# Second attention of a two-attention, two-expert-layer kernel: late tiles projected in two separate steps, each output one step sooner, the last router and gate pair ahead of the last values

## The chip, the cores and the metric

The kernel runs on 8 cores of one Trainium2 chip. Each core works on its own 512 tokens and writes its own part of the output; the cores do not speak to each other. The metric is the device time of the slowest core in microseconds (us). TensorE (PE) multiplies matrices, VectorE (DVE), ScalarE (ACT) and GpSimd (POOL) do elementwise work, SyncE (SP) issues most transfers. Each engine has its own queue, in the order in which the program writes it, and waits at semaphores.

## The reference, cut to what matters

```
x = x + attn_a(layernorm(x))     # grouped attention, 16 heads, groups of 32 tokens
x = x + ffn(layernorm(x))        # 8 experts, every expert on every token, gated by a router
x = x + attn_b(layernorm(x))     # below
x = x + ffn(layernorm(x))        # the same weights again
...
def attn_b(x):                   # 16 query heads, 4 key/value heads, head size 16
    q, k, v = heads(x @ Wq + bq), heads(x @ Wkv + bkv)
    q, k = rope(q), rope(k)      # t * cos + rotate_half(t) * sin
    # each query sees the first 16 tokens and the last 64 up to itself
    attn = softmax(mask(q @ k.T / 4))
    return (attn @ v) @ Wo + bo
```

## The kernel before, in words

A core holds 5 tiles of 128 tokens: tile 0 is what its own tokens look back on, tiles 1 to 4 are its own. The program writes four stages one behind the other into each engine's queue: `attention_a`, `experts` (prefix f1), `attend_b` (prefix at, with `ProjectionB`, prefix ab) and `experts` again (f2). No scheduler moves anything: the order of the calls in each engine's function is the order of its queue.

**The first expert stage** handles tiles 0 to 2 in 16 steps, then tiles 3 and 4 in 16 steps. A step `s` on TensorE is `pair` (the gate and up products of half an expert, L914), then `down` (the product back of an earlier half). Every product is made of three passes over high and low parts. In the first 16 steps low-rank corrections are added into six weight pieces: TensorE makes them in `pe_low_rank`, VectorE adds them in `dve_merge` (L444), one piece a step at steps 2, 3, 5, 6, 8 and 9, out of the two banks `misc_ps` in turn. `router_b`, the router of tiles 3 and 4, reuses these banks: at step 9 TensorE transposes the first half of the normalised tokens into bank 0 (`pe_transposes(0)`, L241), at step 10 the second half into bank 1. Ahead of the first of them it waits for all six merges (`low_added`).

**The second attention** works in eight units: four own tiles `i`, two halves `j` of the heads, `u = 2*i + j`. Tiles 3 and 4 are "late": the expert stage finishes them last, so their normalising, projection (`pe_project`, L1332), rotation (`dve_cos`, L1342 and L1345; `pool_sin`, L1357; `dve_rotate`, L1369 for the queries, L1373 for the keys), split of the keys into high and low parts (`act_hi`, `pool_lo`), transposition (`pe_transpose_k`) and copy (`act_kT`) are done inside this stage. Their units are 4 to 7.

For a unit the chain is this. ScalarE and GpSimd split the queries (`split_hi` L1491, `split_lo` L1481), TensorE transposes them, ScalarE saves them (`save_qT` L1595) and copies the keys of the window (`window` L1512); TensorE makes the scores (`scores`: mask L1747, products L1754); VectorE finds the maximum and subtracts it (L1661, L1671); ScalarE takes the exponential (`exps` L1609); VectorE sums and takes the reciprocal (L1682, L1687); GpSimd multiplies (`normalize` L1568); TensorE transposes (`transpose_p` L1767), ScalarE saves (`save_pT` L1603), TensorE weighs the values (`weigh_values` L1790). After both halves of a tile VectorE saves the result (`save_yT` L1695), TensorE multiplies by the output weights (`output` L1803, L1805), VectorE adds to `x` (`residual` L1701).

The units overlap. Every engine has a `step(u)`: TensorE makes the scores of unit u+2, weighs the values of u-1, transposes the queries of u+3 and the probabilities of u; the others follow. `scores(u)` waits for `keys_ready` of its own unit, that is for `window` of unit u. `r_sum`, the reciprocal, is one buffer, so the reciprocal of a unit waits until GpSimd has used the last one.

At the end of the stage the router of tiles 1 and 2 (L198 to L277) and the first gate and up pair of f2 stand among the last units' work; GpSimd then needs 5.3 us for the router's masks (L338 to L353).

```
def step(i, j):                                   # ScalarE, before
    u = i * U + j
    if has(u, 3): save_qT(u + 3, 1 - j)
    ...
    save_pT(u, j)
    ...
    if u >= 1 and has(u, 4): split_hi(act, i + 2, j, u + 4)
    if u >= 1 and has(u, 3): exps(u + 2)
    if has(u, 4): window(act, i + 2, j, u + 4)
```

Of the kernel before, what the change touches and what calls it, by code (L numbers as in the profile page):

```python
# [15 lines left out]
P = 128  # L16
# [839 lines left out]
def experts(nc, keep, t, spans, banks, blocks, routers, before, out=None, attn_b=None, io=None, pieces=None, tail=None, clear=()):  # L856
# [191 lines left out]
    def vector(dve):  # L1048
# [36 lines left out]
        for b in range(len(blocks)):  # L1085
            cols = columns(b)
            late = (5 if pieces else 2) if b == 0 else 0
            for s in range(S):
# [16 lines left out]
                elif s == 1:  # L1105
# [38 lines left out]
    def tensor(pe):  # L1144
# [19 lines left out]
        for b in range(len(blocks)):  # L1164
            late = (5 if pieces else 2) if b == 0 else 0
            for s in range(S):
                n = b * S + s
                if n:
                    pair(pe, n)
                if n == 2 and blocks[0][1]:  # L1170

                    pe.wait_ge(pad_set, 2 * MIDS)
# [6 lines left out]
                if b < LAST:  # L1179
# [242 lines left out]
def attend_b(nc, keep, t, spans, proj, router, before, first_pair):  # L1422
# [19 lines left out]
    r_sum = t.sb("r_sum", [P, N])  # L1442
# [94 lines left out]

    def sync(sp):
# [24 lines left out]
    def gpsimd(pool):  # L1563
        def normalize(u):
            s = u % RING

            pool.wait_ge(r_ready, u + 1)
            pool.tensor_tensor(probs[s][:], probs[s][:], r_sum[:].unsqueeze(2).to_broadcast([P, N, KEYS]),  # L1568
                               ALU.mult).then_inc(p_ready, 1)
# [11 lines left out]
        proj.pool_sin(late_a)  # L1581
        normalize(0)
        split_lo(pool, 1, 1, 3)
        proj.pool_sin(late_b)
        proj.pool_lo(late_a)
        run(step)
        router.pool_scale()

    def scalar(act):
# [21 lines left out]
        def step(i, j):  # L1611
# [3 lines left out]
            if u == 0:  # L1615
                proj.act_kT(late_a)
                split_hi(act, U, 0, 2 * U)
                exps(U)
                proj.act_hi(late_b)
# [16 lines left out]
        save_qT(1, 1)  # L1636
        meta_and_window(act, 1)
# [4 lines left out]
        split_hi(act, 1, 1, 3)  # L1642
# [3 lines left out]
        proj.act_hi(late_a)  # L1646
        window(act, 1, 1, 3)
        run(step)
        act.activation(keep["warmed"][:], keep["idle"][:, 0:1], ACT.Silu)
        router.act_hi(0)  # L1650
        router.act_logits()

    def vector(dve):
# [21 lines left out]
        def sum_up(u):  # L1675
# [8 lines left out]
            if u >= 1:  # L1684

                dve.wait_ge(p_ready, u)
            dve.reciprocal(r_sum[:], sums[:]).then_inc(r_ready, 1)  # L1687

        def save_yT(i):

            dve.wait_ge(o_ready, i * U + U)
            if i >= 1:

                dve.wait_ge(wo_ready, i)
            dve.tensor_copy(yT[:].rearrange("p r c t -> p c r t"),  # L1695
                            yT_ps[:, 0:YW].rearrange("p (c r t) -> p c r t", r=RH, t=CHUNK)).then_inc(yT_saved, 1)

        def residual(i):

            dve.wait_ge(wo_ready, i + 1)  # L1700
            dve.tensor_tensor(x_sb[:, FIRST_OWN + i, :], x_sb[:, FIRST_OWN + i, :], wo_ps[:, 0:D], ALU.add).then_inc(x_added, 1)  # L1701

        def step(i, j):
# [3 lines left out]
            if j == 1 and i >= 2:  # L1707
                residual(i - 2)
# [3 lines left out]
            if u == 0:  # L1712
                proj.dve_rotate(late_b)
            if has(u, 1):
                sum_up(u + 1)

# [4 lines left out]
        proj.dve_cos(late_a)  # L1721
        sum_up(0)
        find_max(1)
        subtract(1)
        proj.dve_cos(late_b)
        proj.dve_rotate(late_a)
        run(step)

        dve.wait_ge(x_added, router.n)
        router.dve_statistics()  # L1730
        router.dve_normalize()
        residual(OWN_TILES - 2)
# [317 lines left out]
```

## Time and profile before

| | |
|---|---|
| median of 2 runs | 295.77 us (294.81 and 296.72) |
| profiled execution, its own time | 295.65 us |
| span of its slowest core, from first to last instruction | 293.8 us |
| spans of the 8 cores | 287.9 to 293.8 us |
| busy, slowest core | PE 263.9, DVE 177.5, ACT 119.5, POOL 88.5 us |
| chain that ended last, by engine | PE 71%, DVE 14%, issue 5%, ACT 3%, POOL 3% |

The profile is of one execution on the slowest core; all its times count from that core's first instruction. The second attention lies between 162 and 214 us on this clock. The time of the execution is 1.85 us more than the span, and lies inside the two runs' spread. "PEclk" is the granted clock of TensorE: 1.00 is 2.4 GHz, 0.50 is 1.2 GHz. An idle time behind an instruction names what ended it.

### The profile page before, as it was taken

Reading aid. Unit: us, or ns where it says so; the run is one execution under the profiler, and the core shown is the slowest. Engines: PE = TensorE matmul, PEld = TensorE weight load, DVE = VectorE, ACT = ScalarE, POOL = GpSimd, SP = SyncE. Lnnn points to the kernel's source line nnn. Section 1 sums busy time; section 2 is a strip of 40 time slices with the busy share of each in tenths; the row PEclk is TensorE's granted clock in tenths of the full one; section 3 lists DMA queues with packets and bytes.
Section 4 is the critical chain, followed back from the end, with each engine's and each line's share of the span. In section 5 each row is a group of like instructions: output and inputs, shape, how many; then the busy total and the mean of one; then the engine's idle time right before and its main releaser. Section 6 shows DMA issues by size and latency. Waiting matters only on the chain.

```text
span 293.8 us, 7305 instructions; the slowest of 8 cores (287.9 to 293.8 us)
## 1 busy us (share of the span) xinstructions
PE 263.9 (90%) x2847; PEld 229.3 (78%) x2847; DVE 177.5 (60%) x456; ACT 119.5 (41%) x310; POOL 88.5 (30%) x169
## 2 busy tenths in 40 slices
PE   8889786799999799999999777997898999999992
PEld 3446565689899799999999445776688999999992
DVE  4418536726877364785656699578457655765552
ACT  3367430414333233423345726775542344333330
POOL 1396823106312111411225175465332005000000
PEclk9999976569999799999999797899999999999998
DMA  7996600005000000000003002000000000000001
GB/s 180 243 309 237 211 13 2 4 3 171 0 2 1 0 2 0 2 0 3 0 3 58 13 0 56 0 3 3 2 0 2 0 2 0 19 21 3 0 0 36
DMA packets 8017, 11.80 MB, mean 40 GB/s; under 512 B 1165, under 2 KB 3886, under 8 KB 7984
## 3 DMA queue, kind: packets, MB, share of 16 engines
q1 hardware_dynamic: 7260, 11.22, 13.1%
q8 instruction: 22, 0.36, 0.5%
q10 hardware_dynamic: 724, 0.13, 0.2%
q14 instruction: 11, 0.09, 0.1%
HBM read 9.90 MB, written 0.52 MB: 35 GB/s over the span
## 4 chain that ended last, share of the span: by engine, by line
PE 71%; DVE 14%; issue 5%; ACT 3%; POOL 3%; DMA 2%; DVEq 0%; POOLq 0%; ACTq 0%
PE f_gate_ps L914 15%; PE f_out_ps L914 15%; PE f_up_ps L914 15%; PE aa_qkv_ps L769 5%; PE f_misc_ps L1332 2%; PE at_yT_ps L1790 2%; PE aa_s_ps L784 2%; PE at_pT_ps L1767 2%; DMA keep_x<-in_x 2%; PE aa_att_ps L797 1%; ACT at_probsT L1603 1%; DVE f_up_ps L1093 1%; DVE keep_x L1077 1%; PE aa_att_ps L806 1%; DVE at_neg_max L1661 1%
## 5 line engine op out<-in xcount | busy, mean ns | idle before, releaser
L1019 ACT CAST f_mid_hi<-f_up_ps 128x256 fp32r<-128x256 f32 (+1 forms) x64 | 25.2, 393 | 68.1 <-DVE f_up_ps L1093 68.1
L1093 DVE TENSOR_TENSOR f_up_ps<-f_up_ps,f_silu 128x256 f32<-128x256 f32 (+1 forms) x64 | 29.1, 455 | 32.0 <-PE f_up_ps L914 30.6
L914 PE MATMUL f_out_ps<-keep_w_hi,f_mid_hi 128*128 128x256 f32 x144 | 41.4, 287 | 2.5 <-DVE f_mid_lo L1108 2.0
L1108 DVE TENSOR_TENSOR f_mid_lo<-f_up_ps,f_mid_hi 128x256 fp32r<-128x256 f32 (+1 forms) x64 | 28.6, 447 | 24.5 <-ACT f_mid_hi L1019 24.4
L1014 ACT ACTIVATE f_silu<-f_gate_ps 128x256 f32<-128x256 f32 (+1 forms) x64 | 25.9, 404 | 40.1 <-PE f_gate_ps L914 39.9
L421 POOL TENSOR_TENSOR keep_w_lo<-aa_stage,keep_w_hi 128x512 fp32r<-128x512 f32 x24 | 30.0, 1278 | 37.3 <-ACT keep_w_hi L416 37.3
L914 PE MATMUL f_out_ps<-keep_w_lo,f_mid_hi 128*128 128x256 f32 x144 | 40.6, 282 | 0.0
L914 PE MATMUL f_out_ps<-keep_w_hi,f_mid_lo 128*128 128x256 f32 x144 | 40.3, 280 | 0.0
L1077 DVE SCALAR_TENSOR_TENSOR keep_x<-f_out_ps,keep_w_fin,keep_x 128x256 f32<-128x256 f32 x72 | 33.6, 475 | 2.4 <-issue 1.8
L914 PEld LDWEIGHTS f_out_ps<-keep_w_hi,f_mid_hi 128*128 128x128 f32 x144 | 27.2, 189 | 4.2 <-DVE f_mid_lo L1108 3.9
L914 PEld LDWEIGHTS f_out_ps<-keep_w_lo,f_mid_hi 128*128 128x128 f32 x144 | 27.1, 188 | 0.0
L914 PEld LDWEIGHTS f_out_ps<-keep_w_hi,f_mid_lo 128*128 128x128 f32 x144 | 27.1, 188 | 0.0
L914 PE MATMUL f_gate_ps<-keep_xT_hi,keep_w_hi 128*128 128x352 f32 (+1 forms) x64 | 21.0, 329 | 0.0
L914 PE MATMUL f_gate_ps<-keep_xT_lo,keep_w_hi 128*128 128x352 f32 (+1 forms) x64 | 20.1, 313 | 0.0
L914 PE MATMUL f_up_ps<-keep_xT_hi,keep_w_hi 128*128 128x352 f32 (+1 forms) x64 | 20.1, 313 | 0.0
L914 PE MATMUL f_up_ps<-keep_xT_lo,keep_w_hi 128*128 128x352 f32 (+1 forms) x64 | 20.0, 312 | 0.0
L914 PE MATMUL f_gate_ps<-keep_xT_hi,keep_w_lo 128*128 128x352 f32 (+1 forms) x64 | 20.0, 312 | 0.0
L914 PE MATMUL f_up_ps<-keep_xT_hi,keep_w_lo 128*128 128x352 f32 (+1 forms) x64 | 19.9, 310 | 0.0
L914 PE MATMUL f_gate_ps<-f_xT_hi,keep_w_hi 128*128 128x256 f32 x64 | 19.3, 301 | 0.0
L914 PE MATMUL f_up_ps<-f_xT_hi,keep_w_lo 128*128 128x256 f32 x64 | 18.2, 284 | 0.0
L914 PE MATMUL f_up_ps<-f_xT_hi,keep_w_hi 128*128 128x256 f32 x64 | 18.1, 283 | 0.0
L914 PE MATMUL f_gate_ps<-f_xT_lo,keep_w_hi 128*128 128x256 f32 x64 | 18.1, 283 | 0.0
(216 smaller groups left out, 622.5 us busy)
## 6 DMA issues: line engine op xcount, KB each, us to landing
aa_stage<-in_pieces SPq DMA_DIRECT2D x8, 768.0 KB, 10.0
aa_wa<-in_wa SPq DMA_DIRECT2D x1, 768.0 KB, 7.3
out<-keep_x SPq DMA_DIRECT2D x4, 128.0 KB, 1.9
keep_x<-in_x SPq DMA_DIRECT2D x1, 384.0 KB, 4.6
aa_lowA<-in_lowA SPq DMA_DIRECT2D x1, 384.0 KB, 16.9
aa_lowB<-in_lowB SPq DMA_DIRECT2D x1, 384.0 KB, 15.0
ab_w<-in_wb SPq DMA_DIRECT2D x1, 384.0 KB, 3.5
at_vw<-ab_v SPq DMA_DIRECT2D x4, 96.0 KB, 2.7
```

The costliest lines, as they stand in the source:

```text
L421: pool.tensor_tensor(self.keep["w_lo"][:, p, :], self.place(p)[:, 0, :], self.keep["w_hi"][:, p, :].bitcast(F32), ALU.subtract).then_inc(s ...
L769: ins = pe.matmul(o, xT[:, c, a:a + P], wa[:, s, c, :], start=False, stop=(c == DC - 1))
L784: ins = pe.matmul(s_ps[s][g, c * w:(c + 1) * w], qT[g, c, :], kT[g, c].rearrange("p h j -> p (h j)"), start=False, stop=(c == PAIRS - 1))
L914: ins = pe.matmul(out_ap, a, b, start=(n == 1), stop=(n == 3 * len(pairs)))
L1014: act.activation(silu[k][:, cols], gate_ps[k][:, cols], ACT.Silu).then_inc(silu_done, 1)
L1019: act.copy(mid_hi[s % MIDS][:, cols], up_ps[k][:, cols]).then_inc(hi_done, 1)
L1077: ins = dve.scalar_tensor_tensor(xs, out_ps[half][:, k, :], w, xs, ALU.mult, ALU.add)
L1093: dve.tensor_tensor(up_ps[k][:, cols], up_ps[k][:, cols], silu[k][:, cols], ALU.mult).then_inc(mid_done, 1)
L1108: dve.tensor_tensor(mid_lo[s % MIDS][:, cols], up_ps[k][:, cols], mid_hi[s % MIDS][:, cols].bitcast(F32), ALU.subtract).then_inc(lo_done, 1)
L1332: ins = pe.matmul(self.qkv_ps[:, 0:QKV_B], self.xT[i % 2][:, c, :], self.w[:, c, :], start=(c == 0), stop=(c == DC - 1))
L1767: ins = pe.transpose(pT_ps[0:KEYS, n * P:(n + 1) * P], probs[s][:, n, :], ident[:])
L1790: ins = pe.matmul(yT_ps[q:q + VPAD, c * w:(c + 1) * w], vw[0:KEYS, i, c, j * M + m, :], probsT[j][0:KEYS, m * CHUNKS + c, half * w:(half + ...
```

## The change

Five things are moved; almost no work is added or taken away (one more buffer for `r_sum`).

1. In the first expert stage `router_b.pe_transposes(0)` waits for five merges instead of six, and `pe_transposes(1)`, a step later, for the sixth.
2. The two late tiles are taken one by one. Before, both are projected ahead of step 0 and rotated by step 0. Now tile 3 is projected behind the scores of unit 1, turned in step 0 and transposed in step 1; tile 4 is projected in step 1, turned there, and transposed in step 3.
3. On ScalarE `exps(u + 2)` now stands ahead of `save_pT(u)`, and `window` copies the keys of unit u+3 at the end of step u, where it was u+4.
4. `output(i)` is written in one go in an odd step, and `residual` follows in the same step; before, its two halves stood in two steps and the residual a step later.
5. At the end the last router, its logits and the first pair of f2 come ahead of `weigh_values(7)`, and the last tile's `save_yT`, `output` and `residual` are written into the first steps of f2 (`pe_rest`, `dve_rest`).

TensorE, first expert stage, steps 9 and 10, around the second pair of transposes of router tokens into `misc_ps`. Before:

```order
L914 MATMUL f_out_ps<-keep_w_hi,f_mid_hi_160 128x256
L914 MATMUL f_out_ps<-keep_w_lo,f_mid_hi_160 128x256
L914 MATMUL f_out_ps<-keep_w_hi,f_mid_lo_164 128x256
L241 MATMUL f_misc_ps<-keep_ident,f_xn 128x128 x2
L914 MATMUL f_gate_ps<-keep_xT_hi,keep_w_hi 128x352 [waits f1_silu_done]
L914 MATMUL f_gate_ps<-keep_xT_lo,keep_w_hi 128x352
L914 MATMUL f_gate_ps<-keep_xT_hi,keep_w_lo 128x352
```

After:

```order
L914 MATMUL f_out_ps<-keep_w_hi,f_mid_hi_160 128x256
L914 MATMUL f_out_ps<-keep_w_lo,f_mid_hi_160 128x256
L914 MATMUL f_out_ps<-keep_w_hi,f_mid_lo_164 128x256
L241 MATMUL f_misc_ps<-keep_ident,f_xn 128x128 [waits aa_low_added]
L241 MATMUL f_misc_ps<-keep_ident,f_xn 128x128
L914 MATMUL f_gate_ps<-keep_xT_hi,keep_w_hi 128x352 [waits f1_silu_done]
L914 MATMUL f_gate_ps<-keep_xT_lo,keep_w_hi 128x352
```

The second pair carries a wait of its own now; the first pair, 26 rows earlier, keeps its wait but asks for five merges.

ScalarE, second attention, steps 2 and 3 (`at_qT` is saved queries, `at_probs` the exponential, `at_probsT` saved probabilities, `at_q_parts` split queries, `at_keys` the window's keys). Before:

```order
L1595 CAST at_qT_175<-at_qT_ps 128x4x4x32 [waits at_s_ready,at_qT_ready]
L1603 COPY at_probsT_186<-at_pT_ps 112x1024 [waits at_o_ready,at_pT_ready]
L1491 CAST at_q_parts_172<-ab_q 128x8x32 [waits at_qT_ready,ab_rot_done]
L1609 ACTIVATE at_probs_184<-at_probs_184 128x896 [waits at_shift_ready]
L1512 CAST at_keys_176<-ab_kT 128x96 [waits at_s_ready,ab_kT_saved]
L1512 CAST at_keys_176<-ab_kT 128x96 x3
L1595 CAST at_qT_174<-at_qT_ps 128x4x4x32 [waits at_s_ready,at_qT_ready]
L1603 COPY at_probsT_187<-at_pT_ps 112x1024 [waits at_o_ready,at_pT_ready]
```

After:

```order
L1633 CAST at_qT_175<-at_qT_ps 128x4x4x32 [waits at_s_ready,at_qT_ready]
L1647 ACTIVATE at_probs_185<-at_probs_185 128x896 [waits at_shift_ready]
L1641 COPY at_probsT_187<-at_pT_ps 112x1024 [waits at_o_ready,at_pT_ready]
L1495 CAST at_q_parts_172<-ab_q 128x8x32 [waits at_qT_ready,ab_rot_done]
L1516 CAST at_keys_177<-ab_kT 128x96 [waits at_s_ready,ab_kT_saved]
L1516 CAST at_keys_177<-ab_kT 128x96 x3
L1633 CAST at_qT_174<-at_qT_ps 128x4x4x32 [waits at_s_ready,at_qT_ready]
L1647 ACTIVATE at_probs_186<-at_probs_186 128x896 [waits at_shift_ready]
```

The exponential stands second, ahead of the saved probabilities, and the keys behind both are those of one unit earlier: before, `at_keys_176` of unit 6; now `at_keys_177` of unit 5.

VectorE, second attention, from the first sum to the key rotation of step 1 (`ab_qkv`, `ab_by_cos`, `ab_q`, `ab_k_rot`: bias, cosine, query and key rotation of a late tile). Before:

```order
L1682 TENSOR_REDUCE at_sums<-at_probs_182 128x8 [waits at_e_ready]
L1687 RECIPROCAL at_r_sum<-at_sums 128x8 [waits at_sum_ready]
L1661 TENSOR_REDUCE at_neg_max<-at_s_ps 128x4 [waits at_s_ready] x2
L1671 TENSOR_TENSOR at_probs_184<-at_s_ps,at_neg_max 128x448 [waits at_max_ready] x2
L1342 TENSOR_TENSOR ab_qkv_148<-f_misc_ps,ab_bias 128x384 [waits ab_v_done,ab_qkv_ready]
L1345 TENSOR_TENSOR ab_by_cos_150<-ab_qkv_148,ab_rope 128x320 [waits ab_qkv_saved]
L1369 TENSOR_TENSOR ab_q<-ab_by_cos_151,ab_by_sin_153 128x256 [waits ab_sin_done,ab_cos_done]
L1373 TENSOR_TENSOR ab_k_rot<-ab_by_cos_151,ab_by_sin_153 128x64 [waits ab_lo_done]
L1661 TENSOR_REDUCE at_neg_max<-at_s_ps 128x4 [waits at_s_ready] x2
L1671 TENSOR_TENSOR at_probs_185<-at_s_ps,at_neg_max 128x448 [waits at_max_ready] x2
L1369 TENSOR_TENSOR ab_q<-ab_by_cos_150,ab_by_sin_152 128x256 [waits ab_sin_done,ab_cos_done]
L1373 TENSOR_TENSOR ab_k_rot<-ab_by_cos_150,ab_by_sin_152 128x64 [waits ab_lo_done]
```

After:

```order
L1717 TENSOR_REDUCE at_sums<-at_probs_183 128x8 [waits at_e_ready]
L1722 RECIPROCAL at_r_sum_180<-at_sums 128x8 [waits at_sum_ready]
L1346 TENSOR_TENSOR ab_qkv_149<-f_misc_ps,ab_bias 128x384 [waits ab_v_done,ab_qkv_ready]
L1349 TENSOR_TENSOR ab_by_cos_151<-ab_qkv_149,ab_rope 128x320 [waits ab_qkv_saved]
L1696 TENSOR_REDUCE at_neg_max<-at_s_ps 128x4 [waits at_s_ready] x2
L1706 TENSOR_TENSOR at_probs_186<-at_s_ps,at_neg_max 128x448 [waits at_max_ready] x2
L1717 TENSOR_REDUCE at_sums<-at_probs_185 128x8 [waits at_r_ready,at_e_ready]
L1722 RECIPROCAL at_r_sum_181<-at_sums 128x8 [waits at_sum_ready]
L1373 TENSOR_TENSOR ab_q<-ab_by_cos_151,ab_by_sin_153 128x256 [waits ab_sin_done,ab_cos_done]
L1377 TENSOR_TENSOR ab_k_rot<-ab_by_cos_151,ab_by_sin_153 128x64 [waits ab_lo_done]
L1696 TENSOR_REDUCE at_neg_max<-at_s_ps 128x4 [waits at_s_ready] x2
L1706 TENSOR_TENSOR at_probs_183<-at_s_ps,at_neg_max 128x448 [waits at_max_ready,at_pT_ready]
```

The rotation of a late tile now comes straight behind a reciprocal, and the cosine of the second late tile has gone to step 1.

The diff, cut:

```
 # experts, vector
+                if n < 2:
+                    before["dve_rest"][n](dve)
...
 # experts, tensor
+                if n == 1:
+                    before["pe_rest"](pe)
...
-                    if pieces and s == 4 + late:
-                        pe.wait_ge(pieces.low_added, MERGED)
+                    if pieces and s in (4 + late, 5 + late):
+                        pe.wait_ge(pieces.low_added, MERGED - 1 + s - (4 + late))
...
 # attend_b
-    r_sum = t.sb("r_sum", [P, N])
+    r_sum = [t.sb(f"r_sum{s}", [P, N]) for s in range(2)]
...
+    def output(i):
+        ...
+        pe.matmul(wo_ps[:, 0:D], proj.ones[:], proj.bo[:], start=True, stop=False)
+        pe.wait_ge(yT_saved, i + 1)
+        for half in range(2):
+            ins = pe.matmul(wo_ps[:, 0:D], yT[:, half].rearrange("p c t -> p (c t)"), proj.wo[:, half, :],
+                            start=False, stop=(half == 1))
+        ins.then_inc(wo_ready, 1)
+
+    def last_residual(dve):
+        residual(OWN_TILES - 1)
+        dve.wait_ge(x_added, OWN_TILES)
...
 # GpSimd's step
-            if u == 0:
-                split_lo(pool, U, 0, 2 * U)
-                proj.pool_lo(late_b)
+            if u < 2:
+                proj.pool_sin((late_a, late_b)[u])
             if has(u, 1):
                 normalize(u + 1)
-            if u >= 1 and has(u, 4):
+            if has(u, 4):
                 split_lo(pool, i + 2, j, u + 4)
+            if u < 2:
+                proj.pool_lo((late_a, late_b)[u])
+            if u == NU - 3:
+                router.pool_scale()
...
 # ScalarE's step
-            if u >= 1 and u + 2 == NU - 1:
+            if has(u, 2):
                 exps(u + 2)
             save_pT(u, j)
+            if u < 2:
+                proj.act_hi((late_a, late_b)[u])
+            if has(u, 4):
+                split_hi(act, i + 2, j, u + 4)
             if u == 1:
+                proj.act_kT(late_a)
+            if u == 3:
                 proj.act_kT(late_b)
-            if u >= 1 and has(u, 4):
-                split_hi(act, i + 2, j, u + 4)
             if u >= 1 and has(u, 3):
-                exps(u + 2)
-            if has(u, 4):
-                window(act, i + 2, j, u + 4)
+                window(act, *divmod(u + 3, U), u + 3)
...
 # TensorE's step
+            if j == 1 and i >= 1:
+                output(i - 1)
             if u == 1:
+                proj.pe_transpose_k(late_a)
+            if u == 3:
                 proj.pe_transpose_k(late_b)
...
+            if u == 1:
+                proj.pe_project(late_b)
             if has(u, 1):
                 transpose_p(u)
...
 # TensorE's end of the stage
-        weigh_values(NU - 1)
-        output(OWN_TILES - 2, 1)
-        ...
         router.pe_logits()
         first_pair(pe)
         router.pe_logits_back()
+        weigh_values(NU - 1)
```

## Rows read from the trace of the kernel before

**Rows 1.** Stretches of the second attention: length, then busy time by engine, PEclk.
```profile
176.20:179.60 3.40, 1.96 (x14) 0.91 (x12) 3.40 (x7) 3.37 (x11) 1.63 (x5) 1.00 0.23 49
189.00:203.00 14.00, 12.62 (x172) 10.00 (x170) 12.29 (x24) 10.14 (x21) 6.74 (x7) 1.00 0.01 4
203.00:210.00 7.00, 4.95 (x84) 4.26 (x85) 3.92 (x11) 3.07 (x4) 4.26 (x4) 1.00 0.00 0
```

**Rows 2.** Timeline of the first expert stage: start, length, instruction, idle before.
```profile
96.64 0.67 DVE L444 TENSOR_TENSOR aa_stage<-aa_stage,f_misc_ps 128x512 f32<-128x512 f32 x1
97.37 0.44 PE L241 MATMUL f_misc_ps<-keep_ident,f_xn 128*128 128x128 f32 x2 [2.02 <-DVE aa_stage L444]
...
102.56 0.38 PE L241 MATMUL f_misc_ps<-keep_ident,f_xn 128*128 128x128 f32 x2
...
105.43 0.32 PE L914 MATMUL f_gate_ps<-keep_xT_hi,keep_w_hi 128*128 128x352 f32 x1
```

**Rows 3.** One microsecond behind that wait, by engine.
```profile
98.00:99.00 1.00, 1.00 (x5) 1.00 (x4) 0.00 (x0) 0.00 (x0) 0.00 (x0) 0.50 0.00 0
```

**Rows 4.** Timeline: scores of units 4 and 7.
```profile
186.13 0.79 PE L1754 MATMUL at_s_ps<-at_keys,at_qT 64*128 64x112 f32 x8
...
199.02 0.65 PE L1754 MATMUL at_s_ps<-at_keys,at_qT 64*128 64x112 f32 x8
```

**Rows 5.** Timeline of one steady step, by engine: ScalarE, then TensorE and VectorE.
```profile
194.62 1.01 ACT L1603 COPY at_probsT<-at_pT_ps 112x1024 f32<-112x1024 f32 x1 [0.29 <-PE at_pT_ps L1767]
195.53 0.41 ACT L1491 CAST at_q_parts<-ab_q 128x256 fp32r<-128x256 f32 x1
195.83 0.95 ACT L1609 ACTIVATE at_probs<-at_probs 128x896 f32<-128x896 f32 x1
196.69 0.78 ACT L1512 CAST at_keys<-ab_kT 128x96 fp32r<-128x96 f32 x4
...
194.89 0.66 PE L1754 MATMUL at_s_ps<-at_keys,at_qT 64*128 64x112 f32 x8
195.58 1.16 DVE L1661 TENSOR_REDUCE at_neg_max<-at_s_ps 128x4 f32<-128x448 f32 x2 [1.51 <-PE at_s_ps L1754]
196.65 1.15 DVE L1671 TENSOR_TENSOR at_probs<-at_s_ps,at_neg_max 128x448 f32<-128x448 f32 x2
```

**Rows 6.** Groups by line in the steady steps: count, busy us, mean ns.
```profile
L1568 POOL TENSOR_TENSOR at_probs<-at_probs,at_r_sum 128x896 f32<-128x896 f32 x4 | 6.7, 1683 | 8.3 <-DVE at_r_sum L1687 8.3
L1790 PE MATMUL at_yT_ps<-at_probsT,at_vw 112*32 112x64 f32 x160 | 5.4, 220 | 1.8 <-ACT at_probsT L1603 1.5 <-DVE at_yT L1695 0.2
L1682 DVE TENSOR_REDUCE at_sums<-at_probs 128x8 f32<-128x896 f32 x5 | 5.4, 1076 | 0.1
...
L1805 PE MATMUL at_wo_ps<-ab_wo,at_yT 128*128 128x256 f32 x7 | 2.4, 409 | 0.0
...
L1687 DVE RECIPROCAL at_r_sum<-at_sums 128x8 f32<-128x8 f32 x4 | 0.8, 203 | 0.1
```

**Rows 7.** Timeline: rotations on VectorE beside GpSimd's work.
```profile
174.49 1.18 POOL L1357 TENSOR_TENSOR ab_by_sin<-ab_qkv,ab_rope 128x320 f32<-128x320 f32 x1
174.85 1.10 DVE L1369 TENSOR_TENSOR ab_q<-ab_by_cos,ab_by_sin 128x256 f32<-128x256 f32 x1
...
178.15 0.41 DVE L1369 TENSOR_TENSOR ab_q<-ab_by_cos,ab_by_sin 128x256 f32<-128x256 f32 x1
```

**Rows 8.** Timeline: the two late projections, and a split of late keys.
```profile
166.74 2.77 PE L1332 MATMUL f_misc_ps<-ab_w,ab_xT 128*128 128x384 f32 x4
...
170.40 1.56 PE L1332 MATMUL f_misc_ps<-ab_w,ab_xT 128*128 128x384 f32 x4
...
176.51 0.59 POOL L1389 TENSOR_TENSOR ab_k_parts<-ab_k_rot,ab_k_parts 128x64 fp32r<-128x64 f32 x2 [0.34 <-ACT ab_k_parts L1382]
```

**Rows 9.** Timeline: first gate matmul of the last stage, and its last wait.
```profile
214.43 0.28 PE L914 MATMUL f_gate_ps<-keep_xT_hi,keep_w_hi 128*128 128x256 f32 x1
...
225.43 0.39 PE L914 MATMUL f_out_ps<-keep_w_hi,f_mid_hi 128*128 128x256 f32 x1 [1.20 <-DVE f_mid_lo L1108]
```

More of the change, by code:

```diff
@@ L1636, in scalar @@
         save_qT(1, 1)
+        split_hi(act, 1, 1, 3)
         meta_and_window(act, 1)
@@ L1683, in sum_up @@
             dve.wait_ge(sum_ready, u + 1)
[L1684 to L1701, printed above, removed]
+            if u >= 2:
+                dve.wait_ge(p_ready, u - 1)
+            dve.reciprocal(r_sum[u % 2][:], sums[:]).then_inc(r_ready, 1)
         def step(i, j):
@@ L1706, in step @@
                 save_yT(i - 1)
-            if j == 1 and i >= 2:
-                residual(i - 2)
+            if u == 0:
+                proj.dve_cos(late_a)
             if has(u, 2):
@@ L1711, in step @@
                 subtract(u + 2)
-            if u == 0:
-                proj.dve_rotate(late_b)
+            if u == 1:
+                proj.dve_cos(late_b)
             if has(u, 1):
                 sum_up(u + 1)
+            if u < 2:
+                proj.dve_rotate((late_a, late_b)[u])
+            if u == NU - 2:
+                router.dve_normalize()
+            if u == NU - 1:
+                router.dve_lo(0)
+            if j == 1 and i >= 1:
+                residual(i - 1)
+            if u == NU - 3:
+                dve.wait_ge(x_added, router.n)
+                router.dve_statistics()
         find_max(0)
@@ L1720, in vector @@
         subtract(0)
-        proj.dve_cos(late_a)
-        sum_up(0)
         find_max(1)
         subtract(1)
-        proj.dve_cos(late_b)
-        proj.dve_rotate(late_a)
+        sum_up(0)
         run(step)
[L1729 to L1732, printed above, removed]
-        save_yT(OWN_TILES - 1)
-        router.dve_lo(0)
-        residual(OWN_TILES - 1)
     def tensor(pe):
@@ L1793, in weigh_values @@
             ins.then_inc(o_ready, 1)
-        def output(i, half):
-            if half == 0:
-                if i == 0:
-                    pe.wait_ge(proj.qkv_saved, TILES)
-                else:
-                    pe.wait_ge(x_added, i)
-                pe.matmul(wo_ps[:, 0:D], proj.ones[:], proj.bo[:], start=True, stop=False)
-                pe.wait_ge(yT_saved, i + 1)
-            ins = pe.matmul(wo_ps[:, 0:D], yT[:, half].rearrange("p c t -> p (c t)"), proj.wo[:, half, :],
-                            start=False, stop=(half == 1))
-            if half:
-                ins.then_inc(wo_ready, 1)
         def step(i, j):
@@ L1835, in tensor @@
         proj.pe_transpose_x(late_b)
+        scores(1, 1, True)
         proj.pe_project(late_a)
-        scores(1, 1, True)
-        proj.pe_project(late_b)
         run(step)
-        weigh_values(NU - 1)
-        output(OWN_TILES - 2, 1)
-        pe.wait_ge(proj.kT_saved, TILES)
-        router.pe_transposes(0)
-        output(OWN_TILES - 1, 0)
-        output(OWN_TILES - 1, 1)
         router.pe_logits()
@@ L1849, in tensor @@
         router.pe_logits_back()
+        weigh_values(NU - 1)
     return (sync, gpsimd, scalar, vector, tensor), Head(head_pe, head_act, head_pool), dict(
[L1852 removed]
+        shift_ready=shift_ready, pT_saved=pT_saved, qT_saved=qT_saved, yT_saved=yT_saved, x_added=x_added,
+        pe_rest=lambda pe: output(OWN_TILES - 1), dve_rest=(lambda dve: save_yT(OWN_TILES - 1), last_residual))
 def build(nc, io, out):
```

53 lines of the change are left out of this document (29 added, 24 removed).

## The prediction

> **What bounds the kernel now.** I read the spans first, then busy time by stretch, then the timeline of each place that the change touches, and the waits there. The expert stages are bound by TensorE, which is busy almost without a gap. The second attention, 162 to 214 us, is not bound by one engine: in its steady steps TensorE and VectorE are each busy for some 12.5 of 14 us, and in the stretch around the late tiles TensorE for 1.96 of 3.40 [rows 1]. There a chain that goes round from engine to engine sets the time, so an order that lengthens this chain costs more than any engine's load shows. In the first expert stage there is one plain gap: TensorE waits 2.02 us for the sixth merge, which ends at 97.31 [rows 2], though the bank it wants was free with the fifth, a step earlier, and behind the gap the granted clock is 0.50, that is 1.2 GHz [rows 3].
>
> All times below are on the trace's clock of before, whose execution took 295.65 us, 0.12 under the median of the runs shown, which is nothing beside what follows. From no change a measurement of this kernel can tell about 2%, here 5.9 us.
>
> **First expert stage: -3.6 us.** The first transposes need only bank 0, and the last merge into bank 0 is the fifth, so the wait of 2.02 us goes. From 97.37 to the next transposes at 102.56 lie 5.19 us. At full clock the step behind, 102.56 to 105.43, takes 2.87 for 18 matmuls instead of 24 [rows 2]; six more at 0.12 each (a pair of gate and up, 12 of them, takes 1.5 at the stage's end) make 3.6. So the clock gives back 1.6, and the sum is 3.6. What is late next: the second transposes come behind a pair and a double `down`, at 99.0, 1.7 after the sixth merge; the last weight piece, one step on, moves with the same step. The rest of the stage is TensorE's and moves up whole. Bounds: 2.0, if the clock falls all the same, to 3.7.
>
> **Second attention up to the scores of unit 4: +5.3 us.** Here I walk. ScalarE splits unit 3 ahead of unit 1's keys, which holds the first scores by 0.3. The scores of unit 1 now come ahead of the projections, so their subtraction ends at 170.9 and not at 173.9, and the scores of unit 2 start at 171.3, 3 us earlier than before. Then the late tile comes in between. Tile 3 is projected by 170.4. VectorE finishes sum 0 at 172.1 and adds the bias by 172.7; its cosine product has to wait for GpSimd, which is multiplying unit 0 until 173.8 (1.68 us [rows 6]), and ends at 174.3. Why it waits: a rotation that started under GpSimd's sine product took 1.10, ending 0.28 after it, where another took 0.41 [rows 7]; both read two arrays of SBUF, as the cosine and GpSimd's multiplication do. Maximum and subtraction of unit 2 take 2.2 [rows 5], to 176.5; sum and reciprocal 1.08 + 0.20 [rows 6], to 177.75. The reciprocal releases GpSimd's next multiplication at the very moment when the rotation of tile 3 begins: the query part goes through, to 178.1, the key part stands behind GpSimd until 179.95. ScalarE then takes the key's high part, 0.3, and unit 4's split, 0.41 [rows 5], to 180.7; GpSimd splits the queries, 0.9, and the keys, 0.6 [rows 8], to 182.2. In TensorE's queue the key transposition of step 1 waits for that, and behind it stand unit 4's transposition and the projection of tile 4, which starts at 183.0 and takes 1.3 at full clock (its row shows 1.56 with the tail). VectorE has nothing else in its queue meanwhile: cosine to 185.4, sum 2 to 186.65, query part to 187.0, key part behind GpSimd's multiplication to 188.9. ScalarE: high part, split, key copy at 0.3 each, window 0.78 [rows 5], to 190.6. So the scores of unit 4 start at 190.65, where they started at 186.13 [rows 4]: +4.5.
>
> SyncE's transfers of the late values wait for tile 4's copies on GpSimd, now near 186; unit 4's values are weighed in step 5, some 20 us later, so these stay hidden.
>
> Two things bound that. Without the two holds at the port the same walk gives 186.7: +0.6. With TensorE at half clock the projection takes some 1.3 longer (2.77 against 1.56 [rows 8]) and the transpositions 0.4: +6.2. TensorE will be busy for less than half of 173 to 188, less than in the stretch of 1.96 in 3.40 [rows 1], after which it ran at 0.50 in the trace; but from 203 to 210 it was busy for 4.95 of 7 and stayed at 1.00 [rows 1]. I take the middle of full and half clock, +5.3.
>
> The Trainium skill's page "SBUF — State Buffer", section "Who interferes with whom", says that VectorE with two SBUF inputs and GpSimd share a port as an exclusive lock, held for the whole instruction by whoever starts first, and that a reduction never contends. The trace agrees as far as it goes, with 1.10 for 0.41. By this rule alone the key parts would wait for the full 1.68, which is what the walk has taken from the rows.
>
> **Units 4 to 7: +5.85 us.** This is the term that I trust most. `scores(u+3)` waits for the keys of u+3, which ScalarE now copies in step u behind `exps(u+2)`, `save_pT(u)` and `split_hi(u+4)`; and `exps(u+2)` waits for `scores(u+2)`. So each unit's scores wait for the whole round of the last. Before, the keys of u+4 were copied there, one unit ahead, and this round did not close. Its length from one steady step [rows 5]: scores to maximum 0.69, to subtraction 1.07, its length 1.15, then ScalarE 0.04 later; exponential to next 0.86, saved probabilities to next 0.91, split to next 0.30, keys 0.78, 0.05 to TensorE: 5.85. Step 2 takes that. In step 3 ScalarE's first instruction, the saved queries, waits in front: TensorE reaches their transposition only behind the values (32 x 0.03, that is 1.0), a whole output (1.1: a bias matmul and four of 0.41 that overlap [rows 6]) and the key transposition, so the exponential starts 4.15 after the scores and not 2.95; with the key copy, 0.3, the step takes 7.35. Step 4 has no split: 5.55. Sum 18.75 from unit 4 to unit 7; before it was 199.02 - 186.13 = 12.89 [rows 4]. The other bound: TensorE at half clock in these steps, with about a third of each idle, adds some 1 us a step, +3 in all; no row reaches below the round but the 4.3 a step of before, which needs the order of before.
>
> **From the scores of unit 7 to the first gate pair: -3.2 us.** Before 214.43 - 199.02 = 15.4 [rows 4, 9]. Now, from these scores: subtraction ends at 2.9, sum 6 at 4.15, multiplication 6 at 5.9, the router's scale 1.0 later, normalised tokens 7.7, their transposes 8.2; multiplication 7 ends at 8.65, transposition 9.6, values 6 to 10.6, output to 11.7, logits to 12.2. If the normalising meets GpSimd at the port too, 1.1 to 1.7 of this goes: -1.5 is the bound.
>
> **First steps of f2: +0.5 us.** Values 7 and the last output, 1.0 + 1.1, now stand among its pairs. The last wait, 1.20 [rows 9], hangs on GpSimd's masks, which start at the logits as before, so about 1.3 to 1.8 of idle time takes them up. Bounds 0.3 to 0.8. The last residual stands in VectorE's queue in front of the router's weights, but these wait for the masks longer.
>
> **Sum.** -3.6 + 5.3 + 5.85 - 3.2 + 0.5 = +4.85; 295.65 + 4.85 = 300.5.
>
> **The rivals.** *Half clock through the round*: TensorE falls to 1.2 GHz at 173 to 188 and again in the gaps of the round, +0.9 and +3 on the sum: 304.4, slower by 3%. It decides from about 0.4 us a step. For it speaks that TensorE has gaps of some 2 us in each round; against it that 2 us of gaps in 203 to 210 left the clock at 1.00 [rows 1]. *The port doesn't hold*: cosine and rotations run beside GpSimd, the late tiles become cheap, the scores of unit 4 come at 186.7, and the sum is -3.6 + 0.6 + 5.85 - 3.2 + 0.5 = +0.15: 295.8, not slower. It decides once the holds are worth under 1 us of the 3.9 that I give them. Against it stands the 1.10 [rows 7]; for it, that the key part may follow the query part before GpSimd gets in. With TensorE at full clock from 166 on as well, where its first projection ran at half [rows 8], another 1 to 2 us go: 294. *The change doesn't do what it says at the end*: the normalised tokens stay behind GpSimd's last multiplication, and the router and the pair come no earlier than two thirds of what is meant: +1.7, 302.2.
>
> **How the numbers follow.** Chances: the walk as summed, 298.5 to 301.7, 0.46; half clock through the round, 0.20; the router behind GpSimd on top of the walk, 0.12; no holds, 0.22. Slower by over 2%, above 301.7: nearly all of the second, most of the third and a twentieth of the first, 0.33. Faster by over 2%, under 289.9: only if no holds go with errors of 4 us in my walk, 0.05. Within 2%: 0.62. The range reaches from just under the case without holds, 295.2, to the half clock, 304.6.
>
> **What would show it.** In the trace after: no wait ahead of the step-9 transposes, and clock 1.00 behind them; the scores of units 4, 5, 6, 7 some 5.9, 7.3 and 5.5 apart, each released by ScalarE's key copy; key rotations of 1.5 us and more, ending just after GpSimd's multiplication; TensorE idle ahead of the key transposition in step 1; the first gate pair some 12 us behind the last scores. The prediction is wrong if the scores of units 4 to 7 stand under 5 us apart, or if unit 4's start no later than before against the end of the expert stage.

## The result, and the profile after

The changed kernel takes 309.71 us (median of 11 runs, 308.13 to 312.68) against 297.08 for the kernel before: ratio 1.0431, 95% interval [1.0392, 1.0469]. It is slower, as forecast, but by 12.6 us and not 4.85, and above the range given. One of the ten executions of the kernel before (316.46 us, one die at a lower granted clock) is left out of the ratio; the means without it are 12.8 us apart.

The stages of the slowest core, core 7 in both profiles, each from one row of the timeline to the next, in us:

| from, to | before | after | change | forecast |
|---|---|---|---|---|
| start, fifth piece rounded (L416) | 95.67 | 98.34 | +2.67 | 0 |
| to the first half of the router's tokens rounded (L248) | 6.64 | 2.87 | -3.77 | -3.6 |
| to the last sum of the first expert stage (L1077) | 60.03 | 60.03 | 0 | 0 |
| to the scores of unit 4 | 23.79 | 29.72 | +5.93 | +5.3 |
| to the scores of unit 7 | 12.89 | 22.33 | +9.44 | +5.85 |
| to the first gate product | 15.41 | 14.85 | -0.56 | -3.2 |
| to the end | 79.37 | 80.06 | +0.69 | +0.5 |

The first line is no part of the change: it lies in the first attention (the first gate product of the first expert stage starts at 60.38 before and at 62.93 after), and on the eight cores it moves by -2.2 to +3.1. The others are alike on most cores; the fourth is 23.6 to 23.8 before (22.0 on one core) and 29.6 to 29.8 after (28.8 on one).

The wait is gone. The two halves of the router's tokens are transposed 3.58 us apart, where [rows 2] had 5.19, and nothing waits ahead of the first. Timeline of TensorE after (start, length, engine, line, operation, output and inputs, shape, count, and in brackets the idle time and who ended it):

```profile
97.87 0.38 PE L241 MATMUL f_misc_ps<-keep_ident,f_xn 128*128 128x128 f32 x2
...
101.45 0.38 PE L241 MATMUL f_misc_ps<-keep_ident,f_xn 128*128 128x128 f32 x2
```

The round closes, through the engine that was forecast. The same view, scores of units 4 to 7 ([rows 4] of before), and what TensorE does behind those of units 4 and 5:

```profile
190.96 1.10 PE L1776 MATMUL at_s_ps<-at_keys,at_qT 64*128 64x112 f32 x8 [4.30 <-ACT at_keys L1516]
191.99 1.92 PE L1812 MATMUL at_yT_ps<-at_probsT,at_vw 112*32 112x64 f32 x32
193.84 1.12 PE L1504 MATMUL at_qT_ps<-keep_ident,at_q_parts 128*128 128x128 f32 x4
...
198.66 0.66 PE L1776 MATMUL at_s_ps<-at_keys,at_qT 64*128 64x112 f32 x8 [1.81 <-ACT at_keys L1516]
199.25 1.67 PE L1812 MATMUL at_yT_ps<-at_probsT,at_vw 112*32 112x64 f32 x32
200.85 0.58 PE L1566 MATMUL at_wo_ps<-ab_bo,ab_ones 128*128 128x256 f32 x1
201.23 1.90 PE L1569 MATMUL at_wo_ps<-ab_wo,at_yT 128*128 128x256 f32 x4
...
207.70 0.66 PE L1776 MATMUL at_s_ps<-at_keys,at_qT 64*128 64x112 f32 x8 [2.67 <-ACT at_keys L1516]
...
213.29 1.10 PE L1776 MATMUL at_s_ps<-at_keys,at_qT 64*128 64x112 f32 x8 [2.08 <-ACT at_keys L1516]
```

Each is released by the key copy. But the steps are 7.70, 9.04 and 5.59 long, not 5.85, 7.35 and 5.55. The third, which starts with scores at their full-clock length (0.66), is as forecast here and on two more cores; on the other five it is 6.0 to 6.2. In the first, the scores take 1.10 where [rows 5] has 0.66, and values and transposes 1.92 and 1.12; that is half clock. ScalarE shows how this gets into the round:

```profile
194.99 0.59 ACT L1633 CAST at_qT<-at_qT_ps 128x512 fp32r<-128x512 f32 x1 [4.18 <-PE at_qT_ps L1504]
195.47 0.96 ACT L1647 ACTIVATE at_probs<-at_probs 128x896 f32<-128x896 f32 x1
...
203.81 0.59 ACT L1633 CAST at_qT<-at_qT_ps 128x512 fp32r<-128x512 f32 x1 [5.30 <-PE at_qT_ps L1504]
204.30 0.95 ACT L1647 ACTIVATE at_probs<-at_probs 128x896 f32<-128x896 f32 x1
```

VectorE's subtraction of unit 4 ended at 194.28, so the exponential could have begun at 194.3. It stands behind the copy of the transposed queries, which waited for TensorE: 195.47. That is 1.15 of the 1.85 that the step is too long; 0.44 more are the longer scores. In the next step the same copy waits 5.30, for values and an output that are mostly at half clock (1.67 and 1.90 long) and the transposes behind them.

The granted clock by stretch, TensorE alone (stretch, its length, busy time and count, clock, DMA share, GB/s):

```profile
186.00:188.00 2.00, 0.66 (x5) 1.00 0.00 0
188.00:190.00 2.00, 0.00 (x0) 0.83 0.31 66
190.00:192.00 2.00, 1.04 (x10) 0.50 0.52 124
...
200.00:202.00 2.00, 2.00 (x21) 0.50 0.00 0
...
208.00:210.00 2.00, 2.00 (x45) 1.00 0.00 0
...
214.00:216.00 2.00, 2.00 (x36) 0.50 0.04 8
```

0.50 is 1.2 GHz. Half clock stands behind the gap ahead of unit 4, again at 200, and from 213 on, so that values, output and transposes behind the scores of unit 7 are slow too, where before these stretches ran at 1.00 [rows 1]. Behind the gap of 2.67 ahead of unit 6 the clock is 1.00: a gap by itself doesn't say which it will be. On core 0 the gap ahead of unit 6 is 2.67 as well, and there the query transposes behind its scores take 1.02, half clock, and the third step is 6.21. In the walk ahead, tile 4's projection ran at half clock as well, and the chain to the keys of unit 4 goes through it (2.77 us, as the first of [rows 8]):

```profile
182.03 2.77 PE L1336 MATMUL f_misc_ps<-ab_w,ab_xT 128*128 128x384 f32 x4
```


The holds that the prediction puts down to the port are there, one for the cosine and one for each key rotation. VectorE and GpSimd (POOL) after:

```profile
171.59 1.64 DVE L1349 TENSOR_TENSOR ab_by_cos<-ab_qkv,ab_rope 128x320 f32<-128x320 f32 x1
...
176.81 1.70 DVE L1377 TENSOR_TENSOR ab_k_rot<-ab_by_cos,ab_by_sin 128x64 f32<-128x64 f32 x1
...
187.38 1.70 DVE L1377 TENSOR_TENSOR ab_k_rot<-ab_by_cos,ab_by_sin 128x64 f32<-128x64 f32 x1
...
221.24 2.06 DVE L219 TENSOR_SCALAR f_xn<-keep_x,keep_r_mv,keep_r_rstd 128x256 f32<-128x256 f32 x2
```

```profile
171.20 1.68 POOL L1607 TENSOR_TENSOR at_probs<-at_probs,at_r_sum 128x896 f32<-128x896 f32 x1 [6.58 <-DVE at_r_sum L1722]
...
176.67 1.76 POOL L1607 TENSOR_TENSOR at_probs<-at_probs,at_r_sum 128x896 f32<-128x896 f32 x1 [2.41 <-DVE at_r_sum L1722]
...
187.24 1.76 POOL L1607 TENSOR_TENSOR at_probs<-at_probs,at_r_sum 128x896 f32<-128x896 f32 x1 [0.29 <-DVE at_r_sum L1722]
...
221.40 1.75 POOL L1607 TENSOR_TENSOR at_probs<-at_probs,at_r_sum 128x896 f32<-128x896 f32 x1 [0.24 <-DVE at_r_sum L1722]
```

Each held instruction ends just behind GpSimd's. Free of it the same cosine takes 0.49 and the same key rotation 0.22. The fourth row is the router's tokens: two in 2.06 us, where the two in the first expert stage take 0.73.

### The profile page after: what moved, and what is told of

Read it like the earlier page. It is cut to its first block, busy times and chain, and to the rows that moved or that the text cites. A ratio compares the mean times of both kernels' runs of the same rounds, so it can differ in the third digit from the quotient of the medians.

```text
span 308.2 us, 7305 instructions; the slowest of 8 cores (301.9 to 308.2 us)
## 1 busy us (share of the span) xinstructions
PE 269.6 (87%) x2847; PEld 233.7 (76%) x2847; DVE 182.1 (59%) x456; ACT 120.2 (39%) x310; POOL 88.4 (29%) x169
## 4 chain that ended last, share of the span: by engine, by line
PE 72%; DVE 13%; issue 5%; ACT 5%; DMA 2%; POOL 1%; DVEq 0%; ACTq 0%; POOLq 0%
PE f_gate_ps L914 15%; PE f_out_ps L914 15%; PE f_up_ps L914 15%; PE aa_qkv_ps L769 5%; PE at_yT_ps L1812 3%; PE f_misc_ps L1336 2%; PE aa_s_ps L784 2%; DMA keep_x<-in_x 2%; PE at_pT_ps L1789 2%; PE at_s_ps L1776 2%; PE aa_att_ps L797 1%; PE at_wo_ps L1569 1%; ACT at_probsT L1641 1%; DVE f_up_ps L1093 1%; PE aa_att_ps L806 1%
## 5 line engine op out<-in xcount | busy, mean ns | idle before, releaser
L1014 ACT ACTIVATE f_silu<-f_gate_ps 128x256 f32<-128x256 f32 (+1 forms) x64 | 25.9, 405 | 38.9 <-PE f_gate_ps L914 38.8
L1077 DVE SCALAR_TENSOR_TENSOR keep_x<-f_out_ps,keep_w_fin,keep_x 128x256 f32<-128x256 f32 x72 | 33.6, 475 | 2.4 <-issue 1.8
L1607 POOL TENSOR_TENSOR at_probs<-at_probs,at_r_sum 128x896 f32<-128x896 f32 x8 | 13.7, 1710 | 26.8 <-DVE at_r_sum L1722 26.8
L1696 DVE TENSOR_REDUCE at_neg_max<-at_s_ps 128x4 f32<-128x448 f32 x16 | 9.2, 616 | 15.6 <-PE at_s_ps L1776 15.4
## 6 DMA issues: line engine op xcount, KB each, us to landing
aa_lowB<-in_lowB SPq DMA_DIRECT2D x1, 384.0 KB, 14.8
```

The lines of the kernel that those rows point to most:

```text
L1014: act.activation(silu[k][:, cols], gate_ps[k][:, cols], ACT.Silu).then_inc(silu_done, 1)
L1077: ins = dve.scalar_tensor_tensor(xs, out_ps[half][:, k, :], w, xs, ALU.mult, ALU.add)
L1607: pool.tensor_tensor(probs[s][:], probs[s][:], r_sum[u % 2][:].unsqueeze(2).to_broadcast([P, N, KEYS]), ALU.mult).then_inc(p_ready, 1)
L1696: dve.tensor_reduce(neg_max[:, blocks(m)], sc, AX.X, ALU.max, negate=True).then_inc(max_ready, 1)
```

## The experiments

The theory: the change closes a round and puts the late tiles into the chain, as forecast, and what is missing from the forecast is the clock, which the new gaps bring down. The rival: the clock only follows waits that other engines set, and the round or the walk was longer than worked out. In all tables and texts below the stages are f1 to 4 (last sum of the first expert stage to the scores of unit 4), 4 to 7, and 7 to gate, in us; of the eight cores the value that most show.

**The split wait alone** (`e1_first_wait`), put into the kernel before:

```diff
-                    if pieces and s == 4 + late:
-                        pe.wait_ge(pieces.low_added, MERGED)
+                    if pieces and s in (4 + late, 5 + late):
+                        pe.wait_ge(pieces.low_added, MERGED - 1 + s - (4 + late))
```

> The kernel before with one part of the change alone: the wait ahead of the first router transposes asks for five merges and not six. Theory: the gain of 3.8 us in the first expert stage (6.64 to 2.87 from the rounding of the last piece to the transposed tokens) stays to the end, since nothing behind it changes: about 292.5 us against 296, ratio 0.987, with the granted clock 1.00 behind 97 us on every core. Rival: the step was given back by the later merge or by the start of the second attention, and the ratio is 0.995 or more.

Ratio 0.9885 [0.9805, 0.9964]. The stretch from L416 to L248 is 2.85 to 2.87 on every core, and all behind it is as before (f1 to 4 at 23.8 on five cores and 22.2 to 22.4 on three, 4 to 7 at 12.8 to 13.0, 7 to gate 15.4). The gain of 3.8 in this stretch is not given back later; the whole interval lies under 1, so this part of the change is worth having by itself.

**The old order of late tiles, keys and exponential, the rest of the change kept** (`e2_old_walk`): GpSimd's, ScalarE's, VectorE's and TensorE's step functions have the late tiles' calls and `window(u + 4)` where the kernel before had them, and on ScalarE the exponential stands behind the saved probabilities again; outputs, second buffer, tail and split wait are the change's.

```diff
-                window(act, *divmod(u + 3, U), u + 3)
+                window(act, i + 2, j, u + 4)
...
+        proj.pe_project(late_a)
         scores(1, 1, True)
-        proj.pe_project(late_a)
+        proj.pe_project(late_b)
```

> The changed kernel with the late tiles and the key copies put back where the kernel before had them; the split wait, the outputs a step sooner, the second buffer of reciprocals and the new tail stay. Theory: the loss is all in the late tiles' walk (6.0 us) and in the closed round of the key copies (9.5); without them the clock holds at the end and the tail gives its 1.5 to 3.2, so 288 to 291.5 us, ratio 0.975 to 0.985. Rival: the outputs a step sooner or the tail cost by themselves; then no better than the split wait alone, 292.5 us or more.

Ratio 0.9846 [0.9779, 0.9912]: f1 to 4 23.8 and 7 to gate 13.2 on six cores (22.5 and 14.8 on two), 4 to 7 12.6 to 12.8. So the outputs a step sooner cost nothing that shows and the tail gives 2.2. The time, 0.9846 of some 297, is 292.4, a little above the 288 to 291.5 expected, since the wait gave 3.8, the tail 2.2, and the last stage took 0.7 back. All the loss of the change lies in the late tiles and ScalarE's order of keys and exponential, with what follows from them in the tail.

**The clock held** (`e3_warm`). Products that nobody reads: products of zeros into a free part of TensorE's output bank, around the scores of unit 2 (6 and 7) and ahead of the key transposes of tile 3 (20), and repeats of the mask product ahead of the scores of units 4 to 7:

```diff
+        def warm(n):
+            for _ in range(n):
+                pe.matmul(yT_ps[:, YW:2 * YW], keep["idle"][:], keep["idle"][:].unsqueeze(1).to_broadcast([P, 2, P]),
+                          start=True, stop=True)
...
+                for _ in range({4: 10, 5: 5, 6: 5, 7: 5}.get(u, 0)):
+                    pe.matmul(s_ps[:, m, 0:CHUNKS * KEYS], keep["ident_bf"][:], mask, start=True, stop=True)
...
             if u == 1:
+                warm(20)
                 proj.pe_transpose_k(late_a)
```

> The changed kernel with matmuls that nobody reads in TensorE's gaps: ahead of the key transposes of tile 3, and, as repeats of the mask product, ahead of the score products of units 4 to 7. Theory: half clock made the round 22.3 long and not 18.75, and took about 1 us each in the walk and the tail; with the clock held at 1.00 from 176 us on, the scores of units 4 to 7 stand 5.9, 7.4 and 5.6 apart and the time falls by 4 to 6 us against the changed kernel, to 304 to 306, ratio to before 1.025 to 1.03. Rival: the clock only follows the waits, which other engines set; the spacing stays at 7.5, 9 and 6, and the time within 1.5 us of the changed kernel.

Ratio 1.0178 [1.0095, 1.0261]; that is some 7 us less than the change without these products, which only add work, and more than the 4 to 6 expected. The scores of units 4 to 7 on core 0:

```profile
186.40 0.66 PE L1783 MATMUL at_s_ps<-at_keys,at_qT 64*128 64x112 f32 x8 [1.11 <-ACT at_keys L1516]
...
192.29 0.65 PE L1783 MATMUL at_s_ps<-at_keys,at_qT 64*128 64x112 f32 x8 [0.49 <-ACT at_keys L1516]
...
199.72 0.66 PE L1783 MATMUL at_s_ps<-at_keys,at_qT 64*128 64x112 f32 x8 [0.78 <-ACT at_keys L1516]
...
205.31 0.66 PE L1783 MATMUL at_s_ps<-at_keys,at_qT 64*128 64x112 f32 x8 [0.19 <-ACT at_keys L1516]
```

5.89, 7.43 and 5.59 apart, on all eight cores within 0.02, with the clock at 1.00 on all of them from 176 to 208. The forecast's round at full clock was 5.85, 7.35 and 5.55. f1 to 4 is 27.8 to 27.9 on seven cores (29.4 on the other), 7 to gate 13.2 on six (14.6 and 14.8 on the others, where the clock falls again at 212 to 216). So half clock costs 1.9 in the walk, 3.4 to 3.8 in the round and 1.6 at the end, 7 together. The rival falls. The products start behind tile 3's projection, which still takes 2.92 on core 0, at a clock of 0.50, as it does without them; what half clock costs there is not in the 1.9.

**The keys ahead of the exponential** (`e4_keys_ahead`), from step 2 on, with tile 4's keys transposed in step 2:

```diff
                 save_qT(u + 3, 1 - j)
+            if u >= 2 and has(u, 3):
+                window(act, *divmod(u + 3, U), u + 3)
             if has(u, 2):
                 exps(u + 2)
```

> The changed kernel with the round opened: from step 2 on ScalarE copies the keys of unit u+3 ahead of the exponential of unit u+2, and tile 4's keys are transposed one step sooner. Theory: the round was what spaced the scores; they come back to 4 to 5 us apart, 13 to 15 us from unit 4 to unit 7 against 22.3, and the time falls by 7 to 9 us to 301 to 303, ratio 1.015 to 1.02. Rival: the queries' copies or the late tile keep the units as far apart, 18 us or more, and the time falls by less than 4 us.

Ratio 1.0224 [1.0161, 1.0286]. The units stand 5.9, 5.9 and 6.2 apart on four cores, 18.0 together, and 16.8 on the four others, whose mean granted clock is higher (0.922 to 0.938 against 0.916 to 0.917). Neither side's number: the place of the keys was part of the round and not all of it. The exponential still stands ahead of the saved probabilities, and TensorE now waits 1.10 and 1.00 for these ahead of the values, in front of the next scores in its queue.

**ScalarE's whole old order in steps 2 to 4, clock held** (`e8_round_open`): keys first, exponential last, tile 4's keys transposed in step 2 as in `e4_keys_ahead`, otherwise `e3_warm` with two repeats for units 5 to 7 in place of five.

```diff
-            if has(u, 2):
+            if u >= 2 and has(u, 3):
+                window(act, *divmod(u + 3, U), u + 3)
+            if has(u, 2) and (u < 2 or u + 2 == NU - 1):
                 exps(u + 2)
             save_pT(u, j)
...
+            if u >= 2 and has(u, 3):
+                exps(u + 2)
```

> The kernel with the clock held, with the late tiles as the change has them, but ScalarE's order in steps 2 to 4 as before: keys of the next unit first, exponential behind the saved probabilities and the split. Theory: at full clock the closed round alone is the 18.9 us from unit 4 to unit 7; with the keys ahead it goes back to the 13 to 14.5 us of before, and the time falls by 4.5 to 6 us against the kernel with the clock held alone. Rival: the outputs a step sooner or the late tile hold the units apart as well; then 16 us or more remain.

Ratio 1.005 [0.9999, 1.0101]: 4.42, 5.23 and 4.19, together 13.8 on all cores. At full clock ScalarE's order, with the key transposes that go with it, is worth 5.1 us here; the forecast had 5.85 for it. The repeats' own time is in these 13.8: on core 0 TensorE is busy without a wait from the scores of unit 5 to those of unit 7. The time falls by 3.8 us against `e3_warm` and not by 4.5 to 6, and 7 to gate is 14.7 to 14.8 on seven cores, where the clock falls behind the last scores; on the one core that keeps 1.00 it is 13.2.

**The rotation ahead of the sum, clock held** (`e5_warm_rotate`), in steps 0 and 1, with the high and low parts moved up with it:

```diff
+            if u < 2:
+                proj.dve_rotate((late_a, late_b)[u])
             if has(u, 1):
                 sum_up(u + 1)
-            if u < 2:
-                proj.dve_rotate((late_a, late_b)[u])
```

> The kernel with the clock held, and in steps 0 and 1 the rotation of the late tile ahead of the sum that releases GpSimd's next multiplication (high and low parts with it). Theory: the key parts waited for GpSimd's whole multiplication, 1.70 us instead of 0.22, once for each late tile; now they take 0.22 and the scores of unit 4 come 2 to 3.4 us sooner than the 27.9 us behind the first expert stage that the kernel with the clock held needs, 24.5 to 26. Rival: the walk is set by the length of its chain over the engines, not by the holds, and GpSimd's queue or the delayed sums give the time back: 27 us or more.

Its ratio has no interval, so this is read from the trace. Both key rotations take 0.21 now; on cores 2 and 6, which kept the clock, f1 to 4 is 25.9. On the six others it is 26.9 to 27.0, with half clock in the projection of tile 4 (2.09 us on core 0, 1.46 on core 2); only 4 products stand ahead of the key transposes there where `e3_warm` has 20, and that this is the reason is not shown. So the edit, which moves the high and low parts too, was worth 2.0 us of the walk, not the 3.0 that the durations of the key parts give (twice 1.70 for 0.21): on core 2 TensorE now waits 0.39 for GpSimd's split of unit 4, and VectorE 0.82 for its sine product. The cosine of tile 3 is held as before, 1.64.

**The old walk with the clock held** (`e6_old_warm`), and **the same with another tail** (`e7_best`). The first adds `warm` to `e2_old_walk` ahead of the late tiles' transposes, the scores of unit 2 and the values of unit 0; the second also changes:

```diff
+            if u == NU - 2:
+                router.dve_normalize()
             if has(u, 1):
                 sum_up(u + 1)
-            if u == NU - 2:
-                router.dve_normalize()
...
         router.pe_logits()
+        transpose_p(NU - 1)
         first_pair(pe)
```

> The old order of late tiles and keys with the new tail and the split wait, and matmuls that nobody reads in TensorE's gaps from the end of the first expert stage to the values of unit 0. Theory: half clock costs the old walk too; with 1.00 throughout the scores of unit 4 come 22 us or less behind the first expert stage where the same order without them needs 23.8, and the time falls by 1.4 to 2.5 us, ratio to before 0.975 to 0.98. Rival: VectorE's chain sets the old walk, and the clock is worth under 0.7 us there.

> The same, with the tail changed once more: the router's tokens are normalised ahead of the last sum, whose reciprocal releases GpSimd's last multiplication, and the last transposes stand behind the router's products. Theory: in the tail the second half of the tokens waited for GpSimd, 1.77 us instead of 0.41, and the transposes of unit 7 stood in front of the router; without both the first gate pair comes 2 to 3 us sooner than the 13.2 behind the scores of unit 7, and the time falls by 1.5 to 3 us more, ratio to before 0.965 to 0.972. Rival: the last unit's values then come so late among the first pairs of the last stage that this stage gives the gain back; time as without it.

`e6_old_warm`: ratio 0.9713 [0.9668, 0.9758]; f1 to 4 is 19.57 on all eight cores, with the clock at 1.00 from 156 to 200, 4.2 less than without the products, about twice what I expected. 4 to 7 is 13.2 here and was 12.7, so 3.7 of it stays. `e7_best`: 0.9678 [0.9654, 0.9702], 287.81 us, faster than both kernels, and some 1 us under `e6_old_warm`. Its tokens take 0.73 again, but 7 to gate only falls from 13.2 to 12.6 for the two edits together, not by the 2 to 3 us expected: what is late next is VectorE's copy of the values, behind the last sum. VectorE and then TensorE on core 5:

```profile
199.89 0.73 DVE L219 TENSOR_SCALAR f_xn<-keep_x,keep_r_mv,keep_r_rstd 128x256 f32<-128x256 f32 x2 [1.26 <-POOL keep_r_rstd L212]
```

```profile
202.26 1.09 PE L1825 MATMUL at_yT_ps<-at_probsT,at_vw 112*32 112x64 f32 x32 [0.86 <-DVE at_yT L1549]
```

## Why the prediction was wrong

The step that failed is the clock. "I take the middle of full and half clock, +5.3" in the walk, and full clock in the round and the tail; half clock stood only as a bound and as a rival with 0.20, and for the tail not at all. So the sum gave half clock 0.8 us, and the runs show 7.1 in its place, in us:

| term | forecast | clock held from 170 on (`e3_warm`) | half clock adds | after |
|---|---|---|---|---|
| first expert stage | -3.6 | -3.8 | | -3.8 |
| walk to unit 4 | +5.3 (+4.5 at full clock) | +4.1 | +1.9 | +6.0 |
| units 4 to 7 | +5.85 | +6.0 | +3.6 | +9.6 |
| unit 7 to the gate | -3.2 | -2.2 | +1.6 | -0.6 |
| last stage | +0.5 | +0.7 | | +0.7 |
| sum | +4.85 | +4.8 | +7.1 | +11.9 |

The last column is what most cores show. The 0.7 to 0.9 between its sum and the measured 12.6 to 12.8 is not followed up; the start of the slowest core, which differs from execution to execution, is one place where it can lie. That +4.8 with the clock held stands so near to the forecast +4.85 is luck in part: 1.2 too much in the walk against 1.0 too little in the tail.

- **First expert stage.** Right: the wait and the clock behind it, and the second transposes came to no new wait.
- **Walk.** The mechanism was right, holds included. With the clock held 0.4 less than worked out; as much lies in one hold, as the first held key rotation ends 1.84 behind the start of GpSimd's multiplication (176.67 to 178.51), where the walk took 2.2. The bound "no holds, +0.6" is not tested, since the cosine stayed held; with both rotations free, 25.9 is still 2.1 above the 23.8 of before. The late tile lies in the chain there: its projection stands behind the first values and the key transposes in TensorE's queue. And the +4.1 is against an old walk that ran at half clock in part itself: with the clock held that one takes 19.57 (`e6_old_warm`), 8.3 less than the 27.9 here, a part of which is tile 3's projection at half clock.
- **Round.** Right in its path and, at full clock, in each step within 0.1. That TensorE's gaps feed back into it was named, with +3; measured 3.4 to 3.8. I put it aside for one stretch of before that kept its clock with 4.95 of 7 us busy [rows 1]. One stretch that kept its clock was no evidence for another; the first row of the same group, after whose gaps the clock fell, was the nearer one. What exactly lets the clock fall isn't settled by these runs.
- **Tail.** The tokens were held behind GpSimd, as the rival and the bound of -1.5 have it (2.06 us for 0.73). At full clock the tail is 1.0 over the sum; how much of this is the hold isn't shown, as the run without it gained 0.6 together with another edit. Half clock comes on top: in `e2_old_walk`, `e3_warm`, `e5_warm_rotate`, `e6_old_warm` and `e8_round_open`, 7 to gate is 13.2 on every core whose clock stays at 1.00 behind the last scores and 14.6 to 14.8 on every core where it falls.
- **What the rival missed.** "Half clock through the round", 304.4, was the nearest case; it lacked the tail's 1.6 and the rival of the tokens, which I had kept apart as if only one could come.

The Trainium skill's page "SBUF — State Buffer", section "Who interferes with whom", also counts `tensor_scalar` among the operations that can take the pair of ports. The trace agrees: 2.06 for 0.73. The Trainium skill's page "TensorE: Matmul & The Clock Gate", section "HAM oscillation — how this bites in real kernels", describes a kernel that falls back to half clock at every wait between groups of products. This trace shows the same on core 7 at 190, 200 and 214 us, though not behind the gap ahead of unit 6.

## What to carry to other kernels

Where a change opens gaps in front of TensorE, take half clock as the main case, in every stage behind a gap, and add up all the places at which it bites; then ask whether products that nobody reads can stand in the gaps, since here they took back 7 us of the change and 4.2 us of the old order's walk. Look at every core afterwards: in the tail they did not hold the clock on two to eight of the cores (`e3_warm`, `e8_round_open`, `e5_warm_rotate`). And compare two orders at the same clock, or the one whose clock fell looks better or worse than it is. In a pipeline over in-order queues, look for a copy that the next unit needs and that stands behind something the present unit must finish: that closes a round, and its length can be added up from the rows to a tenth of a microsecond a step. And what an instruction is held is not yet time: 3.0 us of held key rotations were worth 2.0, 1.3 us of held tokens, with another edit, 0.6.

## What the runs showed of the hardware

- Products whose results nobody reads, of zeros or of the mask, kept the granted clock at 1.00 through stages that ran at 0.50 in part without them: f1 to 4 fell from 23.8 to 19.57 us, on all eight cores of `e6_old_warm`.
- The held engine pays nearly all: GpSimd's multiplication takes 1.76 instead of 1.68 with a rotation beside it, the rotation 1.70 instead of 0.22. A sum beside GpSimd's sine product isn't held (1.08 against 1.07).
